# Mamba-2 head loop without masks in PSUM: a minimum on VectorE, masked products, and a setup on 128 rows

**Profiler page.** One profiled execution on the slowest core, in us unless ns is written; L12 is line 12 of the kernel. 1 busy time (PEld: TensorE's weight loads), 2 busy tenths in 40 slices (PEclk: granted clock), 3 DMA queues, 4 the chain that ended last, 5 costly groups with the idle time before them and its releaser, 6 DMA issues. The chain is left out here.

```text
span 1591.6 us, 23404 instructions
## 1 busy us (share of the span) xinstructions
PE 1407.6 (88%) x7333; PEld 919.0 (58%) x7336; DVE 1110.0 (70%) x1687; ACT 951.2 (60%) x1976; POOL 801.8 (50%) x630
## 2 busy tenths in 40 slices
PE   4699999999999954685999998599998999999984
PEld 1478787777777832332555563255455855556653
DVE  4666666676666737277999946879898666564645
ACT  4777777767777711155998924599794334543431
POOL 4377887878787724600898930079796100000001
PEclk8799999999999965797999999889999999999995
DMA  4111101111111010101000000120001200000001
GB/s 173 34 34 33 40 33 33 34 33 34 33 33 33 20 70 0 66 1 59 1 1 1 1 1 0 35 88 1 1 1 34 74 1 0 1 1 1 1 1 32
DMA packets 19418, 42.59 MB, mean 27 GB/s; under 512 B 4492, under 2 KB 7764, under 8 KB 18580
## 3 DMA queue, kind: packets, MB, share of 16 engines
q1 hardware_dynamic: 19348, 41.70, 7.8%
HBM read 40.65 MB, written 1.05 MB: 26 GB/s over the span
## 5 line engine op out<-in xcount | busy, mean ns | idle before, releaser
L919 POOL TENSOR_TENSOR m2h_G<-m2h_G,m_cb 128x768 f32<-128x768 f32 x128 | 233.5, 1825 | 79.3 <-ACT m2h_G L955 79.2
L1111 DVE SCALAR_TENSOR_TENSOR m2h_conv<-m2h_ps_x,m_vec,m2h_conv 128x506 f32<-128x506 f32 (+2 forms) x192 | 143.0, 745 | 114.9 <-ACT m2h_conv L965 106.6
L955 ACT ACTIVATE m2h_G<-m2h_ps_diff,m_minus_cum_tok 128x256 f32<-128x256 f32 (+1 forms) x512 | 173.3, 422 | 30.2 <-PE m2h_ps_diff L1031 29.7
L1570 POOL TENSOR_TENSOR bmr_state<-bmr_state,bmr_c_row 128x512 f32<-128x512 f32 x128 | 159.6, 1277 | 28.3 <-DVE bmr_state L1631 28.3
L1570 POOL TENSOR_TENSOR fmr_state<-fmr_state,fmr_c_row 128x512 f32<-128x512 f32 x128 | 159.4, 1275 | 25.4 <-DVE fmr_state L1631 25.3
L117 POOL TENSOR_SCALAR ran_ln_var_eps<-ran_ln_mean_var 128x2 f32<-128x2 f32 x4 | 1.0, 253 | 284.8 <-DVE ran_ln_mean_var L110 284.7
L1690 PE MATMUL bmr_ps_y<-bmr_state,ident 128*128 128x512 f32 x256 | 127.4, 598 | 0.2
L1690 PE MATMUL fmr_ps_y<-fmr_state,ident 128*128 128x512 f32 x256 | 126.5, 594 | 0.2
L998 PE MATMUL m2h_ps_out<-m_wo,m2h_hidden 128*128 (+1 forms) x512 | 120.7, 379 | 0.0
L1631 DVE TENSOR_TENSOR_SCAN bmr_state<-bmr_decay,bmr_ps_inp 128x512 f32<-128x512 f32 x96 | 110.3, 1200 | 13.1 <-PE bmr_ps_inp L1678 8.7
L1631 DVE TENSOR_TENSOR_SCAN fmr_state<-fmr_decay,fmr_ps_inp 128x512 f32<-128x512 f32 x96 | 110.2, 1199 | 11.6 <-PE fmr_ps_inp L1678 8.3
(11 more groups left out here) (397 smaller groups left out, 3567.4 us busy)
## 6 DMA issues: line engine op xcount, KB each, us to landing
m2h_w<-in_m_w SPq DMA_DIRECT2D x64, 256.0 KB, 2.6
raw_w<-in_ra_w SPq DMA_DIRECT2D x8, 768.0 KB, 5.1
m_wo<-in_m_wo SPq DMA_DIRECT2D x1, 4096.0 KB, 14.1
af_factors<-in_L_ffn_factors SPq DMA_DIRECT2D x1, 2048.0 KB, 9.3
raw_w_r<-in_ra_w_r SPq DMA_DIRECT2D x8, 176.0 KB, 3.3
x_feat<-in_x_feat SPq DMA_DIRECT2D x1, 1024.0 KB, 4.9
x_tok<-in_x_tok SPq DMA_DIRECT2D x1, 1024.0 KB, 6.9
bm_w_xz<-in_fm_w_xz SPq DMA_DIRECT2D x1, 1024.0 KB, 5.4
```

The costliest lines, as they stand in the source:

```text
L919: pool.tensor_tensor(G[:, q, b, :, :], G[:, q, b, :, :], chip.m2_cb[:, 2 * half + b, :].unsqueeze(1).to_broadcast([P, 2, M2_BLOCKS]), ALU. ...
L955: e = act.activation(G[:, q, b, h, lo:hi], ps_diff[:, n % 2, lo:hi], ACT.Exp, bias=chip.m2_minus_cum_tok[:, 4 * half + 2 * b + j, h, bass. ...
L1111: m = dve.scalar_tensor_tensor(out=out, in0=ps_x[:, :].rearrange("p (b t) -> p b t", b=2)[:, :, 0:SEQ - back], scalar=chip.m2_vec[:, bass. ...
L1570: pool.tensor_tensor(state[:, j, :], state[:, j, :], c_row[:, S % 2, :], ALU.mult).then_inc(read_ready, 1)
```

**Starting point.**

| what | value |
|---|---|
| time, median of 3 runs | 1590.49 us (1588.23 to 1594.61) |
| profiled execution, its time and span | 1593.99 us, 1591.6 us |
| busy PE, DVE, ACT, POOL | 88%, 70%, 60%, 50% of the span |
| busy 310 to 545 us of the span (235 us) | PE 233.1, DVE 164.5, ACT 167.4, POOL 184.4 us; granted clock 0.99 |
| one step of the head loop, evacuation L965 to the next | 7.66 us (301.49 to 309.15) |
| convolution taps L1111 | 192 of 745 ns |
| head loop begins | 56.6 us |

**Computes.**

```python
dt = jax.nn.softplus(dt + dt_bias)
A = -jnp.exp(A_log)
dA = dt_c * A[None, None, None, :]
cum = jnp.cumsum(dA, axis=2)
diff = cum[:, :, :, None, :] - cum[:, :, None, :, :]
mask = i[:, None] >= i[None, :]
decay = jnp.exp(jnp.where(mask[None, None, :, :, None], diff, -jnp.inf))
scores = jnp.einsum('bcihn,bcjhn->bcijh', C_c, B_c) * decay * dt_c[:, :, None, :, :]
Y_diag = jnp.einsum('bcijh,bcjhp->bcihp', scores, x_c)
...
hidden = yr * jax.nn.silu(gate)
hidden = hidden * lax.rsqrt(var + EPS) * norm_w
return hidden @ out_proj_w
```

**Patch.** The mask matmul in the head loop goes. TensorE broadcasts all three 128-column blocks of a head in one matmul, from a table in which the last block of a sequence is stored a second time, and VectorE takes, for the two diagonal blocks of both heads at once, the minimum of the broadcast sum and the row's own sum in place in PSUM, ahead of the exponential. The upper triangle of the products of B and C is set to zero in the setup instead. In the loop ScalarE takes the tanh of x before the second exponentials, and VectorE's order changes. The setup holds both groups of heads on 128 partitions instead of 96 with two passes; x_tok is loaded there. In the later stage the bias is added on GpSimd and the keys are prepared later.

```diff
-    chip.m2_mask = kept.sb("mask", [P, P], BF16)
-    chip.m2_ident = kept.sb("ident", [P, P], BF16)
-    chip.m2_cum_parts = kept.sb("cum_parts", [3 * 32, 2, TOK], BF16)
+    chip.m2_cum_parts = kept.sb("cum_parts", [3 * 32, 2, BATCH, M2_BLOCKS], BF16)
     chip.m2_dt_tok = kept.sb("dt_tok", [P, TILES, 2, 32])
+    chip.m2_cum_tok = kept.sb("cum_tok", [P, TILES, 2, 32])
...
-        z = sb("z", [3 * 32, 2, TOK])
...
+        z = sb("z", [P, TOK])
+        soft = sb("soft", [P, TOK])
+        cum = sb("cum", [P, TOK])
+        rest = sb("rest", [P, TOK])
+        high, mid, low = sb("high", [P, TOK], BF16), sb("mid", [P, TOK], BF16), sb("low", [P, TOK], BF16)
...
+                def move(rows, group, source):
+                    by_batch = source.rearrange("p (b t) -> p b t", b=BATCH)
+                    sp.dma_start(parts[rows, group, :, 0:SEQ], by_batch).then_inc(parts_moved, 16)
+                    sp.dma_start(parts[rows, group, :, SEQ:], by_batch[:, :, P:]).then_inc(parts_moved, 16)
+
+                sp.wait_ge(parts_ready, 1)
+                move(slice(0, 32), 1, high[64:96, :])
+                move(slice(32, 64), 1, mid[96:128, :])
+                sp.wait_ge(parts_ready, 2)
+                move(slice(64, 96), 0, low[0:32, :])
...
-                pool.tensor_copy(chip.m2_mask[:, :], mask_f[:, :]).then_inc(tables, 1)
-                pool.tensor_copy(chip.m2_ident[:, :], chip.ident[:, :]).then_inc(tables, 1)
                 pool.wait_ge(vec_ready, 2)
+                pool.wait_ge(cb_kept, 1)
+                for a in range(2):
+                    at = a * SEQ
+                    pool.tensor_tensor(chip.m2_cb[:, :, at:at + P], chip.m2_cb[:, :, at:at + P],
+                                       mask_f[:, :].unsqueeze(1).to_broadcast([P, BATCH, P]), ALU.mult).then_inc(cb_masked, 1)
+                pool.wait_ge(cb_masked, 2)
...
+                dve.wait_ge(ln_ready, 1)
+                dve.scalar_tensor_tensor(out=soft[:, :], in0=z[:, :], scalar=0.0, in1=soft[:, :],
+                                         op0=ALU.max, op1=ALU.add).then_inc(dt_ready, 1)
+                dve.wait_ge(dt_ready, 1)
+                dve.wait_ge(a_ready, 1)
+                then_wait(dve.tensor_scalar(z[:, :], soft[:, :], a[:, 0:1], -1.0, ALU.mult, ALU.mult))
+                dve.wait_ge(ones_ready, 1)
+                for b in range(BATCH):
+                    span = slice(b * SEQ, (b + 1) * SEQ)
+                    dve.tensor_tensor_scan(cum[:, span], run_ones[:, :], z[:, span], 0.0,
+                                           ALU.mult, ALU.add).then_inc(cum_ready, 1)
...
+                dve.wait_ge(cum_ready, BATCH)
+                parts = chip.m2_cum_parts
+                then_wait(dve.tensor_copy(high[:, :], cum[:, :]))
+                then_wait(dve.tensor_tensor(rest[:, :], cum[:, :], high[:, :], ALU.subtract))
+                dve.tensor_copy(mid[:, :], rest[:, :]).then_inc(parts_ready, 1)
...
-                dve.wait_ge(cum_ready, 2 * BATCH)
-                parts = chip.m2_cum_parts
-                then_wait(dve.tensor_copy(parts[:, :, :], cum[:, :, :]))
-                then_wait(dve.tensor_tensor(z[:, :, :], cum[:, :, :], parts[:, :, :], ALU.subtract))
-                then_wait(dve.tensor_copy(mid[:, :, :], z[:, :, :]))
-                then_wait(dve.tensor_tensor(z[:, :, :], z[:, :, :], mid[:, :, :], ALU.subtract))
-                then_wait(dve.tensor_copy(parts[32:64, :, :], mid[32:64, :, :]))
-                then_wait(dve.tensor_copy(parts[64:96, :, :], z[64:96, :, :]))
+                dve.wait_ge(parts_ready, 1)
+                dve.tensor_tensor(low[:, :], rest[:, :], mid[:, :], ALU.subtract).then_inc(parts_ready, 1)
+                dve.wait_ge(parts_ready, 2)
+                for rows, group, source in ((slice(0, 32), 0, high), (slice(32, 64), 0, mid), (slice(64, 96), 1, low)):
+                    by_batch = source[rows, :].rearrange("p (b t) -> p b t", b=BATCH)
+                    dve.tensor_copy(parts[rows, group, :, 0:SEQ], by_batch)
+                    dve.tensor_copy(parts[rows, group, :, SEQ:], by_batch[:, :, P:])
...
                         def exps(b):
                             for h in range(2):
                                 n = 2 * b + h
-                                act.wait_ge(diff_made, g * 4 + n + 1)
+                                act.wait_ge(diff_capped, g * 2 + b + 1)
                                 for j, (lo, hi) in enumerate(((0, SEQ), (SEQ, M2_BLOCKS))):
                                     e = act.activation(G[:, q, b, h, lo:hi], ps_diff[:, n % 2, lo:hi], ACT.Exp,
...
-                        exps(1)
                         act.wait_ge(conv_ready, g + 1)
                         act.activation(ps_x[:, :], conv[:, q, :, :].rearrange("p b t -> p (b t)"),
                                        ACT.Tanh).then_inc(tanh_x_ready, 1)
+                        exps(1)
...
-                    at = half * HALF_TOK + b * SEQ
                     for h in range(2):
 
                         wait_if_positive(pe, exp_ready, n * 4 + 2 * b + h - 1)
-                        pe.matmul(ps_diff[:, h, P:SEQ], sel, chip.m2_cum_parts[:, h, at + P:at + SEQ],
-                                  start=True, stop=True)
-                        diagonal = ps_diff[:, h, :].rearrange("p (a i) -> p a i", a=2)[:, :, 0:P]
-                        pe.matmul(diagonal, chip.m2_ident[:, :],
-                                  chip.m2_mask[:, :].unsqueeze(1).to_broadcast([P, 2, P]), start=True, stop=False)
-                        pe.matmul(diagonal, sel, chip.m2_cum_parts[:, h, at:at + SEQ].rearrange("p (a i) -> p a i", a=2),
-                                  start=False, stop=True).then_inc(diff_made, 1)
+                        pe.matmul(ps_diff[:, h, 0:M2_BLOCKS], sel, chip.m2_cum_parts[:, h, 2 * half + b, :],
+                                  start=True, stop=True).then_inc(diff_made, 1)
...
+                def cap_diffs(n, ct, half, b):
+
+                    dve.wait_ge(diff_made, n * 4 + 2 * b + 2)
+                    diagonal = ps_diff[:, :, 0:512].rearrange("p h (a i) -> p h a i", a=2)[:, :, :, 0:P]
+                    own = chip.m2_cum_tok[:, 4 * half + 2 * b:4 * half + 2 * b + 2, :, bass.ds(ct, 1)]
+                    dve.tensor_tensor(diagonal, diagonal, own.rearrange("p a h o -> p h a o").to_broadcast([P, 2, 2, P]),
+                                      ALU.min).then_inc(diff_capped, 1)
+
+                cap_diffs(0, 0, 0, 0)
...
                     add_tap(0)
+                    add_tap(1)
+                    add_tap(2)
+                    if half is not None:
+                        cap_diffs(g, ct, half, 1)
+                        dve.wait_ge(tanh_x_ready, g + 1)
+                        dve.scalar_tensor_tensor(out=xs[:, q, :], in0=ps_x[:, :], scalar=1.0,
+                                                 in1=conv[:, q, :, :].rearrange("p b t -> p (b t)"),
+                                                 op0=ALU.add, op1=ALU.mult).then_inc(xs_ready, 1)
                     if has_prev:
                         before = g - 1 - M2_CT * prev
                         dve.wait_ge(y_made, g)
                         dve.scalar_tensor_tensor(out=ps_y[:, :], in0=xs[:, 1 - q, :], scalar=chip.m2_d[:, bass.ds(before, 1)],
                                                  in1=ps_y[:, :], op0=ALU.mult, op1=ALU.add).then_inc(y_read, 1)
-                    add_tap(1)
-                    add_tap(2)
-                    if half is not None:
-                        dve.wait_ge(tanh_x_ready, g + 1)
-                        dve.scalar_tensor_tensor(out=xs[:, q, :], in0=ps_x[:, :], scalar=1.0,
-                                                 in1=conv[:, q, :, :].rearrange("p b t -> p (b t)"),
-                                                 op0=ALU.add, op1=ALU.mult).then_inc(xs_ready, 1)
-                    if has_prev:
                         hide_previous()
-                    if half is not None:
-                        dve.wait_ge(tanh_g_ready, g + 1)
-                        dve.scalar_tensor_tensor(out=gate[:, q, :], in0=tanh_g[:, :], scalar=1.0, in1=ps_g[:, :],
-                                                 op0=ALU.add, op1=ALU.mult).then_inc(gate_ready, 1)
                     if is_step(g, SUM, STEPS):
                         dve.wait_ge(sums_made, g // M2_CT)
                         dve.tensor_scalar(rms[:, :], ps_turn[:, 0:4], 1.0 / M2_INNER, 1e-5, ALU.mult,
                                           ALU.add).then_inc(rms_ready, 1)
                     if half is not None:
+                        if not is_step(g, STEPS - 1):
+                            cap_diffs(g + 1, (g + 1) % M2_CT if isinstance(g, int) else ct + 1,
+                                      1 if is_step(g, M2_CT - 1) else half, 0)
                         dve.wait_ge(x_turned, g + 1)
```

(110 more changed lines are left out.)

19 lines of the change are left out of this document (6 added, 13 removed).

**Effect.** The edit cost 2.1% of the run time.

| | before | after |
|---|---|---|
| time, median of 4 runs | 1591.07 us | 1625.12 us (1622.96 to 1627.38) |
| ratio after to before | | 1.0213, 95% interval 1.0186 to 1.024 |
| span of the profiled execution | 1591.6 us | 1620.8 us |
| first evacuation of x in the head loop | 64.2 us | 54.6 us |
| from the first to the last of the 64 evacuations | 489.2 us | 525.2 us |

The account below looks back on a forecast made before the run. The prediction took a new ring through VectorE and ScalarE to bound the head loop in place of TensorE. It summed 1590.5 + 8 (loop) - 11 (setup) - 3 (later stage) = 1584 us, range 1570 to 1598.

Parts of the forecast that it names:

- TensorE sets the step of 7.66 us before: Head loop before the change: TensorE has almost no gap, so it sets the step of 7.66 us.
- TensorE would fall to about 7.2 us a step: Head loop: mask matmul dropped, other two merged, 640 streamed columns become 384; TensorE falls to about 7.2 us a step.
- The minimum takes 0.69 to 0.75 us: Head loop, VectorE: two minima of 512 elements a step, operations of that size on PSUM taking 0.69 to 0.75 us.
- a ring of 7.8 us: Head loop: new ring through VectorE and ScalarE, from three dependent taps (2.3) to evacuation (0.8), 7.8 us in all.
- VectorE's work would rise from 5.7 to 7.1 us a step: Head loop: the two added minima raise VectorE's busy time from about 5.7 to 7.1 us a step.
- 0.14 more than now: over 61 steps about 8 us lost: Head loop: ring of 7.8 us, 0.14 more than now, loses about 8 us, not the 28 gained by TensorE alone.
- The setup would save 11 us: Setup: one pass over 128 rows and an earlier start move its end from 56.1 to near 45 us, 11 saved.
- The masking of the products: Setup: masking the products of B and C gives about 2.6 us back from the saving.
- The later stage would save 3 us: Later stage: 2.9 us of bias additions leave VectorE, key preparation moves behind the first sums; 3 us saved.
- The way in which it would end slower: Head loop: minima of 0.75 us each, waits whole on top, ring 8.05 us, kernel 1600 us; chance of slower 0.12.

**Why the kernel became slower and the prediction missed.**

The measured outcome is 1625.1 us against 1591.1, ratio 1.0213; forecast were 1584 us, with 1598 as the upper end.

The main cause: the second minimum on VectorE makes ScalarE's first exponentials wait, these stand ahead of the evacuation of x on ScalarE, and the evacuation feeds VectorE's taps, so that a ring of dependent instructions through VectorE and ScalarE sets the step in place of TensorE. With the steps written out it takes 7.82 us a step against TensorE's 7.66; in the two hardware loops it takes 8.27 and 8.36 us. In one step of the second loop, set beside a written-out one, the difference of 0.54 us lies behind the semaphore waits of the ring, where register instructions of 40 to 81 ns follow. The head loop grew from 489.2 to 525.2 us. Both parts are shown by runs: with all 64 steps written out the changed kernel took 1597.6 us, with the minima left out but the loops kept 1601.1 us, and with both done 1562.2 us. With the evacuation of x put ahead of the first exponentials on ScalarE and all else kept, it took 1606.7 us. That the register instructions, and not something else in the loops' form, make up the difference is read from the legs of one step; no run takes them out alone.

Point by point:

- TensorE sets the step of 7.66 us before: right. Written out, the kernel before keeps 7.66 us in every regular step and takes 1590.9 us; in its loops every other step takes about 7.76.
- TensorE would fall to about 7.2 us a step: right, as far as a run shows it. Without minima and loops the step was 7.28 us and the evacuation waited for TensorE.
- The minimum takes 0.69 to 0.75 us, and a ring of 7.8 us through the taps, the first minimum, xs (the activated x), the skip term (in ps_y), hidden (its product with the gate), the second minimum, the exponentials and the evacuation takes over: right in the size, 0.69 us and 7.81 to 7.82 us in written-out steps, and right in the second minimum. The first minimum was wrongly counted in: xs waits for the tanh of x on ScalarE, which the sum lacked, and follows the third tap by 1.42 us in the kernels with minima and in those without. That the two are about equally long was luck.
- VectorE's work would rise from 5.7 to 7.1 us a step: these are sums of single durations. Its busy time rose from 5.4 us a step (164.5 of 235 us) to 6.8 (192.0 of 235 us at 8.36 us a step), as neighbours overlap; it sets the step in neither kernel.
- "0.14 more than now: over 61 steps about 8 us lost": this is the step that failed. The ring was added up from distances between instructions in a step that is written out, with nothing for an instruction that waits for the one before it with an address in a register, as in the 54 looped steps. There the loops' form adds 0.45 to 0.54 us a step to the ring, 26.6 us over the head loop (525.2 less 498.6). In the kernel before the same form cost only 4.4 us (489.2 less 484.8). The profile before did show the difference: the second and third tap start 0.78 us apart in the written-out step at 303 us, and 0.89 us apart in the looped one at 440 us:

```profile
303.65 1.52 DVE L1111 SCALAR_TENSOR_TENSOR m2h_conv<-m2h_ps_x,m_vec,m2h_conv 128x508 f32<-128x508 f32 x2
...
440.05 0.74 DVE L1111 SCALAR_TENSOR_TENSOR m2h_conv<-m2h_ps_x,m_vec,m2h_conv 128x508 f32<-128x508 f32 x1
440.94 0.75 DVE L1111 SCALAR_TENSOR_TENSOR m2h_conv<-m2h_ps_x,m_vec,m2h_conv 128x510 f32<-128x510 f32 x1
```

- The written-out ring itself lost 9.4 us over the loop (498.6 less 489.2), where 8 were forecast. This agreement is in part luck: the forecast compared 7.8 with 7.66 us, while the looped steps before took 7.71 and 7.72 on average, so the regular steps lost only about 5 us, and the rest came from the first steps (2.6 us) and those around the middle (1.5 us). With both kernels written out the difference is 13.8 us (498.6 less 484.8).
- The setup would save 11 us: its first evacuation came 9.6 us earlier. The masking of the products, last before the loop, took 2.48 us as forecast.
- The later stage would save 3 us: it took 59.8 us instead of 59.4. The same code varies, though: the stage took 59.4 and 62.1 us in the two profiled kernels without the change, and 59.5 to 60.6 us in the five with it, so what the change did here is not settled, and 3 us are not seen. VectorE did start the sums earlier, but GpSimd had the four bias additions first, which waited for their table's transfer and took 4.94 us against 2.86 on VectorE, and only then the reciprocal root that the first scaling needs. That scaling came 12.8 us after the stage's start, before the change 13.3. After the change, the additions and that scaling:

```profile
1253.34 4.94 POOL L1927 TENSOR_TENSOR x_tok<-x_tok,bme_b_out 128x512 f32<-128x512 f32 x4 [8.85 <-DMA bme_b_out<-in_bm_b_out]
...
1258.69 0.72 POOL L1936 TENSOR_TENSOR bme_rstd<-bme_var_eps,minus_half 128x2 f32<-128x2 f32 x1
...
1259.45 0.73 DVE L2107 TENSOR_SCALAR late<-late,bme_mean_var,bme_rstd 128x256 f32<-128x256 f32 x2 [3.64 <-POOL bme_rstd L1936]
```

- The way in which it would end slower, minima of 0.75 us with waits whole on top and 8.05 us a step, named about the right ring but not its cost: the minima took 0.69 us, and the gaps in the loops were longer. Even this slower case gave 1600 us, against 1625 measured.

Put together, the spans moved by +29.2 us where -6 was forecast. Of these 35 us, 26.6 are what the loops' form adds to the ring, 1.4 the ring itself, 1.4 the setup, 3.4 the later stage, and 2.4 lie in stretches that the change does not touch. The last two shares are no larger than the scatter of unchanged code.

What stays open: no run removes the register instructions one by one, neither from the ring here nor from the kernel without minima, where the loop's form cost 0.64 us a step (7.92 against 7.28); for that kernel no legs were set side by side either. The 0.45 us of the first loop were not taken apart.

**What to carry to other kernels.**

Before work is moved to an engine with idle time, write down the ring in which it will stand, start to start, with the engine's program order in it, and compare it with the step of the busiest engine; here VectorE was busy 70% before the change, and the ring still came out longer. Look at which wait each instruction really starts behind: the first minimum stood between two instructions of the ring and cost nothing. Inside a hardware loop, take the gap of a dependent pair from a looped step, not from a written-out one, and add it for each wait of the ring; where the ring bounds, writing the steps out is worth trying: here it took 27.5 us off the changed kernel (1625.1 less 1597.6). When an operation is moved to free one engine, look at what that other engine does next and who waits for it.

**What the runs showed of the hardware.**

- A register instruction placed with the wait of a tap on VectorE took 57 ns in the median (57 to 81), and two dependent taps started 0.89 us apart with it and 0.78 us without. The Trainium skill, "VectorE: DVE Perf Modes", section "Two Vector instructions with no wait between them", names a register operation among those that the sequencer handles alone. The trace agrees in that it lists them under VectorE's queue, not as busy time; yet an instruction behind a wait starts later by them.
- Writing out all 64 steps made the kernel before 0.2% faster (ratio 0.9981, 0.9962 to 0.9999). It moved more instructions by DMA (0.97 MB against 0.62 in the queue for them). In the profiled execution the head loop gained 4.4 us and the code behind it took 4.9 us longer; whether loading instructions has a part in that, or only the scatter of unchanged code, is open.
- A minimum of 512 float32 elements per partition, in place in PSUM against a broadcast operand in SBUF, took 690 ns, about as long as a product of the same size (685 ns).
